# Both centring products ahead of both variances in the last normalisation, and the shared expert's multiplications ahead of the gate's replacements

## The edit

In the last normalisation TensorE does both halves' centring products before both variances, and ScalarE both squares before both roots. VectorE does the multiplications of steps 0 and 1 before the replacements and not after the weights are set. TensorE turns the weights after the input products of step 4 instead of step 2, and ScalarE copies them after the Silu of step 3 instead of step 1. The sums begin after the input products of step 5 instead of step 4. `gate_features` is the old loop body made into a function.

```diff
--- before.py
+++ after.py
@@ -886,7 +886,11 @@
             fork = nc.cur_bb
             act.br_cond(act.value_load(go_on[0:1, 0:1]) > 0, "act_further", "act_onward")
             nc.switch_bb("act_onward", parent=fork)
-            ln_apart(5)
+            for j in range(NH):
+                ln_squares(5, j)
+            for j in range(NH):
+                ln_root(5, j)
+                ln_root_square(5, j)
             for j in range(NH):
                 act.wait_ge(ln_out, counted(5, first) + j + 1)
                 a.activation(y_hi[:, half(j)], y[:, half(j)], ACT.Copy).then_inc(y5_high, 1)
@@ -900,7 +904,7 @@
                 if n >= NH:
                     act.wait_ge(gated, n - NH + 1)
                 a.activation(sil[:, n % NH, :], ps[:, in_banks(n)[0], :], ACT.Silu).then_inc(sil_ready, 1)
-                if n == NH - 1:
+                if n == 2 * NH - 1:
                     for j in range(NH):
                         act.wait_ge(comb_ready, j + 1)
                         a.activation(comb_t[:, half(j)], ps[0:NE, 6 + j, :], ACT.Copy).then_inc(comb_copied, 1)
@@ -1222,28 +1226,7 @@
             for j in range(NH):
                 dve.wait_ge(x_next, j + 1)
                 layer_norm(5, j)
-            g16 = gate[:, :, 0:NE]
-            for j in range(NH):
-                tokens = range(j * LT // NH, (j + 1) * LT // NH)
-                some = gate[:, tokens[0]:tokens[-1] + 1, 0:NE]
-                dve.wait_ge(gate_exp, j + 1)
-                link(v.tensor_scalar(some, some, 1.0, None, ALU.add))
-                link(v.reciprocal(some, some))
-                for m in tokens:
-                    v.max(top[:, m, :], gate[:, m, :]).then_inc(topped, 1)
-            dve.wait_ge(topped, LT)
-            link(v.tensor_reduce(gate_s[:], top[:, :, 0:ETOP], AX_X, ALU.add))
-
-            link(v.memset(top[:, :, ETOP:8], -1.0))
-            for m in range(LT):
-                v.match_replace(picked[:, m, :], top[:, m, :], gate[:, m, :], -2.0).then_inc(topped, 1)
-            dve.wait_ge(topped, 2 * LT)
-            link(v.reciprocal(gate_s[:], gate_s[:]))
-            link(v.scalar_tensor_tensor(comb[:], picked[:, :, 0:NE], -1.5, g16, ALU.is_lt, ALU.mult))
-            v.tensor_tensor(comb[:], comb[:], gate_s[:].unsqueeze(2).to_broadcast([P, LT, NE]), ALU.mult)\
-             .then_inc(comb_set, 1)
-
-            for n in range(UNITS * NH):
+            def gate_features(n):
                 dve.wait_ge(sil_ready, n + 1)
                 dve.wait_ge(he_ready, n + 1)
                 if n >= UP_RING + NH:
@@ -1255,6 +1238,32 @@
                     dve.wait_ge(he_used, n - RING + 1)
                     dve.wait_ge(gated, n + 1)
                     v.tensor_tensor(h_e[:, n % RING, :], features, share[:, EPAIRS - 1, half(n % NH)], ALU.mult).then_inc(last_set, 1)
+
+            g16 = gate[:, :, 0:NE]
+            for j in range(NH):
+                tokens = range(j * LT // NH, (j + 1) * LT // NH)
+                some = gate[:, tokens[0]:tokens[-1] + 1, 0:NE]
+                dve.wait_ge(gate_exp, j + 1)
+                link(v.tensor_scalar(some, some, 1.0, None, ALU.add))
+                link(v.reciprocal(some, some))
+                for m in tokens:
+                    v.max(top[:, m, :], gate[:, m, :]).then_inc(topped, 1)
+            dve.wait_ge(topped, LT)
+            link(v.tensor_reduce(gate_s[:], top[:, :, 0:ETOP], AX_X, ALU.add))
+
+            link(v.memset(top[:, :, ETOP:8], -1.0))
+            for n in range(NH):
+                gate_features(n)
+            for m in range(LT):
+                v.match_replace(picked[:, m, :], top[:, m, :], gate[:, m, :], -2.0).then_inc(topped, 1)
+            dve.wait_ge(topped, 2 * LT)
+            link(v.reciprocal(gate_s[:], gate_s[:]))
+            link(v.scalar_tensor_tensor(comb[:], picked[:, :, 0:NE], -1.5, g16, ALU.is_lt, ALU.mult))
+            v.tensor_tensor(comb[:], comb[:], gate_s[:].unsqueeze(2).to_broadcast([P, LT, NE]), ALU.mult)\
+             .then_inc(comb_set, 1)
+
+            for n in range(NH, UNITS * NH):
+                gate_features(n)
             dve.wait_ge(he_used, (UNITS - 1) * NH + 1)
             v.tensor_tensor(x[:, half(0)], ps[:, 6, :], x[:, half(0)], ALU.add).then_inc(fin_set, 1)
             dve.wait_ge(he_used, UNITS * NH)
@@ -1715,14 +1725,14 @@
 
             def summed_by(n):
 
-                return 0 if n < RING else min(n - NH - 1, max(NH, 2 * n - CAUGHT_UP - NH))
+                return 0 if n < IN_RING + NH else min(n - NH - 1, max(NH, 2 * n - CAUGHT_UP - NH))
 
             pe.wait_ge(expert_split, 2)
             for n in range(UNITS * NH):
                 if n == 1:
                     gate_products(1)
                 in_products(n)
-                if n == NH:
+                if n == IN_RING + NH - 1:
                     pe.wait_ge(comb_set, 1)
                     for m in range(LT):
                         b, col = divmod(m * P, HALF)
```

More of the change, by code:

```diff
@@ L1224, in _ @@
                 layer_norm(5, j)
+            def gate_features(n):
+                dve.wait_ge(sil_ready, n + 1)
+                dve.wait_ge(he_ready, n + 1)
+                if n >= UP_RING + NH:
+                    dve.wait_ge(he_set, n - UP_RING - NH + 1)
+                features = h_e[:, n, :] if n < NH else up[:, n % UP_RING, :]
+                v.tensor_tensor(features, ps[:, in_banks(n)[1], :], sil[:, n % NH, :], ALU.mult).then_inc(gated, 1)
+                if n == UNITS * NH - 1:
+                    dve.wait_ge(share_in[EPAIRS - 1], 16 * P // EH)
+                    dve.wait_ge(he_used, n - RING + 1)
+                    dve.wait_ge(gated, n + 1)
+                    v.tensor_tensor(h_e[:, n % RING, :], features, share[:, EPAIRS - 1, half(n % NH)], ALU.mult).then_inc(last_set, 1)
             g16 = gate[:, :, 0:NE]
```

## The program it belongs to

```python
x = x + _L1_xattn_ref(_layernorm(x), ctx_1024, ctx_1024, mask, ...)
x = x + _L1_ffn_ref(_layernorm(x), gate_w, ws_in, vs_in, ws_out, e_win, e_vin, e_wout)

def _layernorm(x, axis=-1, eps=1e-05):
    m = jnp.mean(x, axis=axis, keepdims=True)
    v = jnp.var(x, axis=axis, keepdims=True)
    return (x - m) / jnp.sqrt(v + eps)

def _L1_ffn_ref(x, gate_w, ws_in, vs_in, ws_out, e_win, e_vin, e_wout):
    E, K = 16, 4
    xf = x.reshape(T, d)
    g = sigmoid(xf @ gate_w.T)
    topv, topi = jax.lax.top_k(g, K)
    wn = topv / jnp.sum(topv, axis=-1, keepdims=True)
    combine = zeros_like(g).at[arange(T)[:, None], topi].add(wn)
    hin = jnp.einsum('td,edh->eth', xf, e_win)
    vin = jnp.einsum('td,edh->eth', xf, e_vin)
    h = silu(hin) * vin * combine.T[:, :, None]
    routed = jnp.einsum('eth,ehd->td', h, e_wout)
    shared = silu(xf @ ws_in) * (xf @ vs_in) @ ws_out
    return (shared + routed).reshape(b, s, d)
```

## Where the time went without the edit

| what | value |
|---|---|
| median of 3 runs | 347.14 us (346.99 to 348.44) |
| the profiled execution's own time | 348.29 us |
| its span in the profile | 346.6 us |
| mean granted TensorE clock | 0.972 of full speed |
| TensorE busy (PE) | 326.8 us, 94% |
| VectorE busy (DVE) | 256.2 us, 74% |
| ScalarE busy (ACT) | 215.1 us, 62% |
| GpSimd busy (POOL) | 173.4 us, 50% |

### Profiler output for the unedited kernel

The page is one execution under the profiler, slowest core; times in us unless marked ns, Lnnn a source line. Parts: engine busy times, 40 slices in busy tenths (PEclk is TensorE's granted clock), DMA queues, the critical chain, the costliest instruction groups (busy, mean ns, idle before and its releaser), DMA issues.

```text
span 346.6 us, 5000 instructions
## 1 busy us (share of the span) xinstructions
PE 326.8 (94%) x1368; PEld 238.3 (69%) x1368; DVE 256.2 (74%) x409; ACT 215.1 (62%) x543; POOL 173.4 (50%) x144
## 2 busy tenths in 40 slices
PE   8499999979999999999999999999999997989993
PEld 4386676657788888888888888674468863667661
DVE  4789999968998888898898898963063577853232
ACT  3579888887877777777777777554550064633220
POOL 3885445413499683977834796020110550208750
PEclk9789999998999999999999999999999699999998
DMA  7604423590303205043032100000000002029701
GB/s 214 197 8 146 152 76 113 173 313 5 113 0 113 94 22 182 25 158 113 0 113 77 37 15 0 2 0 0 0 3 0 2 0 68 1 88 236 169 1 66
DMA packets 12636, 26.83 MB, mean 77 GB/s; under 512 B 2324, under 2 KB 3864, under 8 KB 12616
## 3 DMA queue, kind: packets, MB, share of 16 engines
q1 hardware_dynamic: 12160, 26.44, 25.3%
q10 hardware_dynamic: 456, 0.16, 0.2%
HBM read 19.32 MB, written 0.59 MB: 57 GB/s over the span
## 4 chain that ended last, share of the span: by engine, by line
PE 75%; DVE 18%; ACT 3%; DMA 2%; issue 2%; ACTq 1%
DVE pmax L1008 15%; PE ps L1321 9%; PE ps L1425 7%; PE ps L1430 7%; PE ps L1422 7%; PE ps L1421 7%; PE ps L1431 7%; PE ps L1432 7%; PE ps L1713 4%; PE ps L1461 3%; PE ps L1704 2%; PE ps L1702 2%; PE ps L1703 2%; PE ps L1501 2%; PE ps L1580 2%; DMA w_dense<-in_dense_w 2%
## 5 line engine op out<-in xcount | busy, mean ns | idle before, releaser
L1024 DVE TENSOR_TENSOR e_lo<-ps,e_hi 128x512 fp32r<-128x512 f32 (+1 forms) x102 | 69.9, 686 | 18.3 <-ACT ps L804 18.3
L803 ACT ACTIVATE e_hi<-ps 128x512 fp32r<-128x512 f32 (+1 forms) x102 | 60.6, 595 | 34.5 <-PE ps L1425 34.4
L1027 DVE TENSOR_TENSOR e_sum<-ps,e_sum 128x512 f32<-128x512 f32 (+1 forms) x102 | 69.4, 681 | 0.0
L804 ACT ACTIVATE ps<-ps 128x512 f32<-128x512 f32 (+1 forms) x102 | 60.7, 595 | 0.0
L1008 DVE TENSOR_REDUCE pmax<-ps 128x1 f32<-128x1284 f32 x40 | 56.3, 1483 | 1.1 <-PE ps L1363 1.1
L1363 PE MATMUL ps<-c_hi,y_hi 128*128 (+1 forms) x120 | 36.0, 409 | 7.6 <-issue 4.9
L1425 PE MATMUL ps<-y_lo,w_hi 128*128 128x512 f32 x102 | 41.5, 407 | 0.9 <-ACT y_lo L796 0.9
L1421 PE MATMUL ps<-y_hi,w_hi 128*128 128x512 f32 x102 | 40.8, 400 | 0.0
L1422 PE MATMUL ps<-y_hi,w_lo 128*128 128x512 f32 x102 | 40.8, 400 | 0.0
L1431 PE MATMUL ps<-e_lo,cn_hi 128*128 128x512 f32 x100 | 39.7, 397 | 0.0
L1430 PE MATMUL ps<-e_hi,cn_hi 128*128 128x512 f32 x100 | 39.7, 397 | 0.0
(11 more groups left out here) (258 smaller groups left out, 635.0 us busy)
## 6 DMA issues: line engine op xcount, KB each, us to landing
z<-share_rows SPq DMA_DIRECT2D x16, 256.0 KB, 6.9
c_in<-in_ctxT SPq DMA_DIRECT2D x12, 320.0 KB, 3.0
wm<-in_ctxT SPq DMA_DIRECT2D x10, 320.0 KB, 3.6
w_hi<-c_hi SPq DMA_DIRECT2D x10, 320.0 KB, 2.5
w_lo<-c_lo SPq DMA_DIRECT2D x10, 320.0 KB, 3.1
c_in<-in_ctx SPq DMA_DIRECT2D x10, 320.0 KB, 3.4
wm<-in_wmT SPq DMA_DIRECT2D x1, 768.0 KB, 4.5
wp<-in_wpT SPq DMA_DIRECT2D x1, 768.0 KB, 6.8
```

The costliest lines, as they stand in the source:

```text
L803: a.activation(e_hi[rows, buf, half(j)], bank, ACT.Exp)
L804: a.activation(bank, bank, ACT.Exp).then_inc(e_ready, 1)
L1024: v.tensor_tensor(e_lo[rows, buf, half(j)], bank, e_hi[rows, buf, half(j)].bitcast(F32), ALU.subtract).then_inc(p_ready, 1)
L1027: v.tensor_tensor(e_sum[rows, half(j)], bank, e_sum[rows, half(j)], ALU.add)\
```

## A guess before measuring

The prediction took a serial chain of small steps between TensorE, ScalarE, VectorE and GpSimd, then TensorE alone, to bound the kernel. Its sum was 347.1 - 1.3 + 0.1 = 345.9 us, range 344.9 to 347.2 us.

## Timing with the edit

New time over old: 1.0046, so close to no change.

The changed kernel takes 349.22 us (median of 22 runs, 346.88 to 351.56), the kernel before 347.30 us (22 runs, 346.19 to 350.34). The ratio is 1.0046, 95% interval 1.0028 to 1.0064: slower by 0.46%, about 1.6 us by the ratio (the medians lie 1.9 us apart). A stretch of half TensorE clock ahead of the changed code (268.5 to 276 us in the profile before, 266 to 276 us in the one after) has another length in each profile. Single runs of each kernel here spread over 3 to 5 us, so single spans can't be compared.

What follows compares the result with a forecast made beforehand.

Steps and rivals of the forecast that it cites:

- 0.2 us, mostly hidden in another wait: Last normalisation: centring product of 1.07 us moved ahead of the first variance loses some 0.2 us, mostly inside the multiplications' wait.
- priced TensorE's products at 0.229 us: TensorE's fourth and fifth input products: twelve products of 0.229 us, by the 36.1 us stretch, cost 2.75 us.
- TensorE's hole of 1.5 us: TensorE idle in 302.70:304.20 us; multiplications ending near 303.4 instead of 305.4 us remove about 1.3 us of it.
- the expected 302.8 us: Time at which TensorE may start its fourth and fifth input products, about 302.8 us, after the earlier multiplications.
- GpSimd's delay: Weights' rows reach GpSimd some 1.6 us later, so it starts the routed features that much later than 312.76 us.
- over 1 us of slack: TensorE's sums against GpSimd's routed features: starting the sums one step later leaves slack of over 1 us.
- the way to the other side that the prediction named: TensorE's sums wait throughout for GpSimd's later features, the hole returns at the end: 348.7 us, thought unlikely.

## Afterwards

### Why the prediction was wrong

**The main cause.** The change is slower because its first part (both centring products ahead of both variances, both squares ahead of both roots) opens a gap of 1.86 us in TensorE ahead of the first gate products, and the granted clock then falls to half (0.52, the level of 1.2 GHz) for 3.40 us. With this part alone the kernel took 349.27 us beside 347.34 us. The kernel before, with only four products that keep TensorE busy taken out, fell to half clock in the same place and took 349.03 us beside 347.40 us. The changed kernel with eight more such products kept the full clock and took 347.61 us instead of 349.22 us. So a fall of the clock without the new order brings a loss of the same size, and the new order without the fall brings none that the interval of about 1 us can show.

**The step that failed.** The prediction, 345.9 us with a range of 344.9 to 347.2 us, charged the first part with 0.2 us, mostly hidden in another wait. That part alone measured 1.9 us by the medians, 1.5 us by the ratio (interval 0.5 to 2.5 us). The forecast worked out how much later the first half and how much earlier the second half would be, and priced TensorE's products at 0.229 us as in the kernel before, where the granted clock was 1.00. But that clock belonged to the old order, in which the gaps of 0.69 and 1.07 us had a variance and a centring product between them, and four keep-busy products (whose result nothing reads) ended 0.04 us before the gate products. In the new order those four run right behind the variances and end at 293.72 us, and nothing follows until 295.58 us. The sum had no term for that gap or for the half clock behind it.

**How the loss reaches the end.** The second half's gate exponential starts at 301.45 instead of 299.65 us, 1.80 us later. The terms, which add up to 1.78 us:

- 0.59 us at the first gate products (295.58 against 294.99 us, of which 0.30 us is a shift of the whole stretch);
- 0.61 us in the other four keep-busy products, those behind the first gate products (1.64 against 1.03 us);
- 0.67 us in the six input products behind them (2.32 against 1.65 us);
- less 0.09 us in the second gate products (0.80 against 0.89 us).

The two middle terms are the half clock, and they even understate it: the 1.65 us of before held a short wait for GpSimd, and with the gap filled by eight more keep-busy products the six input products took 1.39 us. The Trainium skill, "TensorE: Matmul & The Clock Gate", section "The HAM clock gate (the "warmup" mystery)", says that the clock is gated by how busy the engine has lately been, and that the throttled state is the default which activity lifts. The traces agree: 0.23 us per product became 0.43 us behind the gap.

With the gap filled, the second half's exponential starts 10.80 us after the refinement (298.42 against 287.62 us); before it was 10.86 us (299.65 against 288.79 us), and in the changed kernel 12.36 us. So in these profiles the order itself costs nothing there, 0.06 us less than before where the prediction charged 0.2 us, and the clock costs 1.56 us.

The gate's weights, and with them the output, come later in turn. With the first part alone the weights are set 1.03 us later after the last refinement than before (16.15 against 15.12 us), and the output is issued 1.04 us later. In the kernel before with four keep-busy products taken out it is 0.76 us (15.88 us) and 0.79 us.

**The second part: the mechanism was right, the pay was not secure.** This part puts the shared expert's two multiplications in front of the replacements. The prediction expected TensorE's hole of 1.5 us to be filled by multiplications done earlier, for 1.3 us. The hole is gone in every profile that has this part. In the changed kernel the expected 302.8 us for the fourth pair of input products became 304.42 us, as everything ahead of it was late. With this part alone it was met: 302.24 us, 13.99 us after the last refinement, where the forecast, counted from that of before, has 14.0 us. Alone, this part gave 346.79 us beside 347.34 us, ratio 0.998 with an interval of 0.9942 to 1.0017, which is no shown gain. In its profile TensorE is 1.29 us ahead of the kernel before when it reaches the third sum, as forecast, and then waits there 2.03 us for GpSimd. With the third sum two steps later the wait is gone and the stretch from the last refinement to the output took 51.20 us against 52.48 us before, a gain of 1.28 us in one profile each; the medians (346.93 against 347.40 us) don't confirm it.

**GpSimd's delay was mis-sized.** The forecast had the weights' rows reach GpSimd 1.6 us later, and over 1 us of slack because the sums start one step later. The number for the slack comes out, but not by that reason: only the first sum moves, and the third, the one that waits for GpSimd's first product, stays behind the input products of step 9. Before, TensorE reached it at 316.59 us, about 2.5 us after that product ended (312.76 us and 1.3 us of work). A gain of 1.29 us ahead of it leaves about 1.2 us. What missed is the delay. With the second part alone GpSimd started 3.25 us later after the last refinement (27.22 against 23.97 us): 1.43 us until the store of the weights was issued, and 1.82 us since that store took 3.74 us up to the issue of the reads behind it, and not 1.92 us. With a store as before the wait of 2.03 us would have been 0.2 us, an estimate from these rows. With the gap filled the store took 3.47 us and the wait was 1.57 us, so there too the longer store accounts for nearly all of it. Why the store takes longer isn't known.

In the changed kernel the store took 1.93 us, and GpSimd starts 3.23 us later (315.99 against 312.76 us). The weights are set 2.83 us later: 1.80 us from the gate chain above, 1.51 us for the multiplications with the wait for ScalarE ahead of them, less 0.47 us in the steps between (below). TensorE pays with a wait of 0.45 us at the third sum. So the way to the other side that the prediction named (TensorE waits for GpSimd) is real, but small here, and the loss came by a way that it didn't name.

**A small gain that no term of the forecast named.** VectorE's 128x64 addition on the second half of the gate took 0.66 us before, beside a GpSimd subtraction that ran until 300.53 us, and 0.20 us after, when GpSimd was idle (its subtraction had ended at 300.21 us):

```profile
299.24 1.29 POOL L648 TENSOR_TENSOR y_lo<-y,y_hi 128x512 fp32r<-128x512 f32 x1 [1.28 <-ACT y_hi L892]
...
299.91 0.66 DVE L1230 TENSOR_SCALAR gate<-gate 128x64 f32<-128x64 f32 x1 [0.26 <-ACT gate L895]
```

```profile
301.70 0.20 DVE L1247 TENSOR_SCALAR gate<-gate 128x64 f32<-128x64 f32 x1 [2.35 <-ACT gate L899]
```

The Trainium skill, "SBUF — State Buffer", section "SBUF: two separate sides", says that VectorE and GpSimd share a pair of ports which one instruction holds to its end. The two additions agree with that: the first ends at 300.57 us, just behind GpSimd's subtraction.

**What stays open.** From the last refinement to the output the changed kernel took 0.72 us more than before, and the first part alone 1.04 us more (53.52 us), in one profile each; the ratios of the times say 1.6 us (interval 1.0 to 2.2) and 1.5 us (0.5 to 2.5). So the loss that the profiles locate lies within the interval for the first part, and below it for the whole change. The rest isn't located. Part of it may lie ahead of the changed code: the mean granted clock was 0.971 or less in 13 of 22 runs of the changed kernel and in 8 of 12 with the first part alone. The 3.40 us at half clock take 0.005 off that mean (an estimate, half of 3.40 us in 346 us), and at 0.976 or less were 8 of the 29 runs of the kernel before. So the early stretch at half clock seems to have been longer more often; whether the change does that isn't shown.

### What to carry to other kernels

A reorder that makes TensorE's work denser can also make its gap longer; look at the granted clock behind each gap, and ask what the new order does to the products that keep the engine busy: their place, just ahead of the work that must run fast, matters and not only their number (here four behind the variances left the gap, and twelve filled it). A term for the clock belongs in the sum even where every row of before says 1.00. Work taken forward ahead of a chain that feeds transfers pays only as far as there is slack at the transfers' consumer, and the time of a transfer can differ from one kernel to the next (1.92 to 3.74 us here), so find that wait and its slack first.

### What the runs showed of the hardware

- Short idle times can cost the clock: with 0.69 and 1.07 us idle in the normalisation, and about 2 us of work between, it held at 1.00 in the kernel before and with the second part alone (there 0.69 and 1.06 us). With 0.39 and 1.86 us, or with 0.69, 1.07 and 0.97 us, it fell to about 0.5 for 3.40 us, all of which TensorE was busy.
- The granted clock did not fall in the gap but 0.9 to 1.1 us after work had begun again, so the slow products are not the ones that waited.
- The store of the 64 KB of weights, up to the issue of the reads behind it, took 1.92 or 1.93 us in four profiles and 3.18, 3.47 and 3.74 us in three, all three with the multiplications in front and the clock full. Why isn't known.
